# Two fused layers on eight cores: the order of the last blocks and of y loads, the place of the weight copies, and the engine of the first sums

**Profiler page.** The page is one execution under the profiler, slowest core; times in us unless marked ns, Lnnn a source line. Parts: engine busy times, 40 slices in busy tenths (PEclk is TensorE's granted clock), DMA queues, the critical chain, the costliest instruction groups (busy, mean ns, idle before and its releaser), DMA issues.

```text
span 2021.7 us, 25812 instructions; the slowest of 8 cores (2007.0 to 2021.7 us)
## 1 busy us (share of the span) xinstructions
PE 1889.5 (93%) x9050; PEld 862.8 (43%) x9224; DVE 1026.2 (51%) x1513; ACT 554.9 (27%) x782; POOL 168.4 (8%) x321
## 2 busy tenths in 40 slices
PE   6999999999999999999999999997999999999940
PEld 2444444444444444445444444443544444444410
DVE  0684456553455467562355556646234444513458
ACT  3522232221343433321333333322021111112100
POOL 2011110000000000000000000000000000011100
PEclk9999999999999999999999999998999999999975
DMA  9788887886667689974699989999569999855985
GB/s 151 126 138 137 138 175 158 167 183 160 176 211 225 208 182 222 221 143 75 132 199 229 217 186 210 242 247 222 123 146 227 236 237 242 241 155 157 321 294 204
DMA packets 118495, 387.25 MB, mean 192 GB/s; under 512 B 13408, under 2 KB 13408, under 8 KB 118368
## 3 DMA queue, kind: packets, MB, share of 16 engines
q0 software_dynamic: 45648, 170.84, 48.2%
q1 hardware_dynamic: 72720, 214.76, 32.7%
HBM read 390.43 MB, written 122.42 MB: 254 GB/s over the span
## 4 chain that ended last, share of the span: by engine, by line
PE 80%; DMA 10%; DVE 6%; issue 2%; ACT 1%; SPq 0%; POOL 0%; DVEq 0%; ACTq 0%; POOLq 0%
PE P_ L424 74%; DMA zr_<-zd 4%; DMA xr_<-yd 2%; DMA out<-xr_ 2%; PE psE_ L424 1%; DMA U_<-xT 1%; PE P_ L375 1%; PE P_ L435 1%; DMA yd<-xr_ 1%; DVE U_ L609 1%; DVE xr_ L609 1%; PE psM_ L460 1%; DVE U_ L600 1%; PE psM_ L391 1%; DVE U_ L598 1%
## 5 line engine op out<-in xcount | busy, mean ns | idle before, releaser
L424 PE MATMUL P_<-U_,w_ 128*128 128x512 bf16 x7840 | 1746.8, 380 | 13.1 <-DMA w_<-wF 2.9
L424 PEld LDWEIGHTS P_<-U_,w_ 128*128 128x128 bf16 x8000 | 784.1, 98 | 953.7 <-issue 16.3
L548 DVE TENSOR_TENSOR accS_<-accS_,zst_ 128x512 f32<-128x512 f32 x186 | 128.4, 690 | 382.6 <-ACT sqe_ L809 381.7
L808 ACT ACTIVATE zst_<-P_,bis 128x512 bf16<-128x512 f32 x192 | 131.3, 684 | 490.1 <-PE P_ L424 360.0
L598 DVE TENSOR_TENSOR zr_<-zr_,mb_ 128x1024 bf16<-128x1024 bf16 x96 | 66.2, 690 | 234.6 <-DMA zr_<-zd 233.6
L809 ACT ACTIVATE sqe_<-P_,bis 128x512 bf16<-128x512 f32 x256 | 174.4, 681 | 0.0
L561 DVE TENSOR_TENSOR accQ_<-accQ_,sqe_ 128x512 f32<-128x512 f32 x248 | 169.6, 684 | 0.0
L853 ACT CAST U_<-xr_ 128x1024 bf16<-128x1024 f32 x64 | 66.9, 1045 | 362.9 <-DVE xr_ L609 362.9
L808 ACT ACTIVATE U_<-P_,bis 128x512 bf16<-128x512 f32 x64 | 44.0, 687 | 379.4 <-PE P_ L435 269.4
L609 DVE TENSOR_TENSOR xr_<-xr_,zr_ 128x1024 f32<-128x1024 f32 x96 | 117.7, 1226 | 17.3 <-DVE zr_ L600 17.3
L905 POOL DMA_DIRECT2D w_<-wF x104 | 55.1, 530 | 714.1 <-PE P_ L424 298.7
(11 more groups left out here) (80 smaller groups left out, 545.4 us busy)
## 6 DMA issues: line engine op xcount, KB each, us to landing
w_<-wF POOLq DMA_DIRECT2D x104, 544.0 KB, 9.9
w_<-wA POOLq DMA_DIRECT2D x96, 512.0 KB, 8.7
xr_<-xT SPq DMA_DIRECT2D x64, 512.0 KB, 11.2
yd<-xr_ SPq DMA_DIRECT2D x64, 512.0 KB, 9.0
w_<-wsF POOLq DMA_DIRECT2D x48, 544.0 KB, 4.6
zd<-zst_ SPq DMA_DIRECT2D x96, 256.0 KB, 9.0
zr_<-zd SPq DMA_DIRECT2D x96, 256.0 KB, 11.6
xr_<-yd SPq DMA_DIRECT2D x48, 512.0 KB, 9.6
```

The source lines that it names most:

```text
L424: m = t.matmul(bank[:], wt[:, q * 128:(q + 1) * 128], col(U[c], k), start=(k == 0), stop=(k == KT - 1 and kind != "F"))
L548: held(v.tensor_add(tgt, tgt, src))
L808: a.activation(z, P[n % 4][:], AF.Identity, bias=b)
```

**Old kernel.**

- time, median of 3 runs (lowest to highest): 2121.45 us (2017.11 to 2379.25)
- the profiled execution, time: 2023.51 us
- its span, slowest core (all cores): 2021.7 us (2007.0 to 2021.7)
- TensorE busy: 1889.5 us (93%), 9050 matmuls
- VectorE busy: 1026.2 us (51%)
- ScalarE busy: 554.9 us (27%)
- HBM: 254 GB/s over the span
- TensorE's waits in all for `w_<-wA` / `w_<-wF`: 16.0 us / 2.9 us
- TensorE's waits for VectorE's `sqb_` (statistics of the end): 28.3 us and 11.1 us

**Computes.**

```python
def layernorm(x): return (x - mean(x)) / sqrt(var(x) + 1e-5)     # over 4096 features
x = x + layernorm(layernorm(x) @ W.T + b)                        # W: 4096 x 4096
h = layernorm(x)
p = softmax(h @ W_router.T)                                      # 8 experts, top 2, renormalised
t = einsum('td,erd->ter', h, lora_A)                             # rank 16
lora = einsum('ter,eor,te->to', t, lora_B, w) * 2.0
out = x + layernorm(h @ W_base.T + b_base + lora)
```

**Patch.** It makes four edits. `HEAD = True`: the sums of chunk 0's raw x are accumulated on VectorE in f32 and reduced by one f32 matmul, and the square sums follow the raw matmuls two groups later. `COPY_AT`: in stage 2 the twelve blocks whose bf16 goes to DRAM are no longer the last twelve but those at steps 0, 1, 12, 13 and 24 to 31. `JOINT`: in stage 3 blocks 30 and 31 are loaded once; chunk 2 takes both, then chunk 3 takes both, and chunk 3's blocks 20 to 29 follow, so the stage has 42 steps in place of 44. `early_in`: chunk 3's early y loads begin only after chunk 2's twelfth group, two per step and then four, where they began with its first group, one per step and then three; chunk 2's last pass begins at the step that holds chunk 3's joint blocks. `ASTORE` is False, so what hangs on it does nothing; those lines are left out below.

```diff
...
 SCR_A = 16
 SCR_F = 12
 FOLD = True
+COPY_AT = (0, 6, 12, 13, 14, 15)
 HILO = True
 PRE = True
-HEAD = False
+HEAD = True
 LAG = 2 if HEAD else 0
 PA = 12
 FIN_A = PA + 1
...
     plain = list(range(OC))
     stage(0, "A", plain, (0, 1), None)
     stage(1, "A", plain[OC - SCR_A:] + plain[:OC - SCR_A], (2, 3), (0, 1))
-    stage(2, "F", plain, (0, 1), (2, 3))
+    rest = iter(plain[:OC - SCR_F])
+    copied = iter(plain[OC - SCR_F:])
+    stage(2, "F", [next(copied if k // 2 in COPY_AT else rest) for k in plain],
+          (0, 1), (2, 3))
     ls = 0
     for oc in range(OC - SKEW):
         steps.append((3, ls, "F", oc, (2, 3)))
         ls += 1
-    for c in (2, 3):
-        for oc in range(OC - SKEW, OC):
-            steps.append((3, ls, "F", oc, (c,)))
+    for chunks, ocs in (((2,), range(OC - SKEW, OC - 2)), ((2, 3), (OC - 2, OC - 1)),
+                        ((3,), range(OC - SKEW, OC - 2))):
+        for oc in ocs:
+            steps.append((3, ls, "F", oc, chunks))
             ls += 1
     return steps
 
 
 STEPS = build_steps()
 NSTEP = len(STEPS)
+
+JOINT = NSTEP - (SKEW - 2) - 2
 
 
 def build_units():
...
             pairs = [(i, 0), (i, 1)]
         if FOLD and i in (2, 3):
             pairs = [(i - 2, 2), (i - 2, 3)]
+        if i in (JOINT, JOINT + 1):
+            pairs = [(2 + i - JOINT, OC - 2), (2 + i - JOINT, OC - 1)]
         for c, o in pairs:
             k = place.get((kind, c), 0)
             place[(kind, c)] = k + 1
...
 
 
 UNITS, UNIT_OF = build_units()
-POS = {(st[0], o): u[3] for st, us in zip(STEPS, UNITS) for u in us for o in (u[2],)}
+POS = {(st[0], u[1], u[2]): u[3] for st, us in zip(STEPS, UNITS) for u in us}
 UNITS_BY = [sum(len(u) for u in UNITS[:i + 1]) for i in range(NSTEP)]
 H_BY = [sum(1 for st in STEPS[:i + 1] if st[2] == "H") for i in range(NSTEP)]
 FIRST = 2 if FOLD else 0
...
                 return [(b, 4 * (ls - FIN_B) + g) for g in range(4)]
             return []
 
-        END2 = OC
+        END2 = STEPS[JOINT + 1][1]
 
         def outs(ls):
 
...
                 return [(3, 0, 2 * (ls - 1)), (3, 0, 2 * ls - 1)]
             if 9 <= ls <= 16:
                 return [(3, 1, 2 * (ls - 9)), (3, 1, 2 * ls - 17)]
-            if SKEW and ls > END2:
-                g = 2 * (ls - END2 - 1)
+            if ls >= END2:
+                g = 2 * (ls - END2)
                 return [(4, 2, g), (4, 2, g + 1)] if g < NG else []
             return []
 
         def early_in(ls):
 
-            if END2 < ls <= END2 + NG // 2:
-                return [ls - END2 - 1]
-            if END2 + NG // 2 < ls:
-                k = NG // 2 + 3 * (ls - END2 - NG // 2 - 1)
-                return range(k, min(k + 3, NG))
+            if END2 + 5 <= ls <= END2 + 8:
+                k = 2 * (ls - END2 - 5)
+                return [k, k + 1]
+            if END2 + 8 < ls:
+                k = NG // 2 + 4 * (ls - END2 - 9)
+                return range(k, min(k + 4, NG))
             return []
 
         LEFT = []
...
                 if kind == "H":
                     bank = psE[c % 2]
                 else:
-                    n = UNIT_OF[(kind, c, POS[(s, oc)])]
+                    n = UNIT_OF[(kind, c, POS[(s, c, oc)])]
                     bank = P[n % 4]
                     if kh == 0 and n >= 4:
                         t.wait_ge(z_ev, n - 3)
...
                     head_stats(1)
                     half(i, 0, 1)
                     half(i, 1, 1)
+                    continue
+                if i == JOINT:
+                    for no in range(2):
+                        for ii in (JOINT, JOINT + 1):
+                            half(ii, 0, no)
+                            half(ii, 1, no)
+                            if (no, ii) == (1, JOINT):
+                                stats(4, "z", 2)
+                if i in (JOINT, JOINT + 1):
                     continue
                 if FOLD and i in (2, 3):
                     if i == 2:
...
                     t.wait_ge(wx_ok, s)
                     spread_weights(BG[s][0], s, psM[1], False)
                     spread_weights(BG[s][1], s, psM[0], True)
-                if SKEW and s == 3 and ls == END2:
-                    stats(4, "z", 2)
-            if not SKEW:
-                stats(4, "z", 2)
             stats(4, "z", 3)
 
         def vector_program(v):
...
                             v.wait_ge(wer_a, 2 * (s - 1) + c % 2 + 1)
                             v.tensor_mul(hp[c][:], psE[c % 2][:], hp[c][:]).then_inc(hp_ok, 1)
                 else:
-                    if SKEW and ls == END2:
+                    if ls == END2:
                         split(4, "z", 2)
-                    if SKEW and ls == END2 + 1:
                         variance(4, "z", 2)
                         v.wait_ge(ib_ok, LN[(4, "z", 2)] + 1)
                     for ss, c, g in outs(ls):
...
                         ring_y(ss, c, g, ss == 3)
             for n, c, o, k in UNITS[NSTEP - 1]:
                 unit_sums(n, c, o, k, 3)
-            if not SKEW:
-                split(4, "z", 2)
             split(4, "z", 3)
             for ss, c, g in LEFT:
                 if g == 0:
...
                         a.wait_ge(wer_pe, s)
                         a.copy(hp[BG[s][0]][:], psM[1][:]).then_inc(wer_a, 1)
                         a.copy(hp[BG[s][1]][:], psM[0][:]).then_inc(wer_a, 1)
-                elif SKEW and ls == END2 + 1:
+                elif s == 3 and ls == END2:
                     inverse(4, "z", 2)
                 if i >= FIRST:
                     evacuate(i)
-            if not SKEW:
-                inverse(4, "z", 2)
             inverse(4, "z", 3)
 
         def gpsimd_program(g):
...
                             g.wait_ge(w_half, o // 2 + 1 - H_BY[o // 2])
                         elif FOLD and o in (1, 5):
                             g.wait_ge(mm_unit, o + 2)
+                        elif o == 2 * JOINT + 1:
+                            g.wait_ge(mm_unit, UNITS_BY[JOINT] + 1)
                         else:
                             g.wait_ge(mm_unit, UNITS_BY[o // 2])
                     if kind == "H":
```

More of the change, by code:

```diff
@@ L28 @@
 FOLD = True
+COPY_AT = (0, 6, 12, 13, 14, 15)
 HILO = True
+ASTORE = False
 PRE = True
-HEAD = False
+HEAD = True
 LAG = 2 if HEAD else 0
@@ L810, in evacuate @@
                                  bias=b).then_inc(z_ev, 1)
+                    if ASTORE and s < 3 and k % 2 == 1:
+                        a.wait_ge(z_ev, n + 1)
+                        a.dma_start(zd[s // 2, c, oc // 2],
+                                    zst[p][pair % 2][:]).then_inc(z_out[p][pair % 2], 16)
             def square(s, c, g, src):
@@ L854, in scalar_program @@
                             square(s, c, g, xr[r % NX][:])
+                            if ASTORE:
+                                a.wait_ge(bg_a, SQ[(s, c, g)] + 1)
+                                a.dma_start(yd[c, g], xr[r % NX][:]).then_inc(xr_out[r % NX], 16)
                     kind2 = "x" if s == 0 else "y"
@@ L930, in spill @@
                 s = STEPS[i][0]
-                if s == 3:
+                if s == 3 or ASTORE:
                     return
@@ L976, in store @@
             def store(s, c, g):
+                if ASTORE and s < 3:
+                    return
                 y.wait_ge(y_ok, YN[(s, c, g)] + 1)
```

**Predicted.** The prediction took the DMA engines to bound the kernel in the end stage. Gains of 10 us (end), 4 us (head) and 1 us (moved copies), 15 us from about 2018, led to a forecast of 2004 us, range 1989 to 2025 us.

**After the run.** Faster: a run takes 1.4% less time than it did.

The kernel after takes 1993.69 us (median of four runs, 1992.53 to 1994.13). Of the kernel before, the runs of 2017.11 and 2020.68 us are compared; those of 2121.45 and 2379.25 us, over 5% longer, are left out, and so are the runs of the experiments in which the cores of one die showed a lower granted clock and the time was some per cent longer. The ratio of the two kernels is 0.9859, 95% interval 0.9812 to 0.9905: 1.41% faster, 28 us of 2018 by the ratio, where 14 us were forecast. The times themselves differ by 25 us, the spans of the profiled executions by 30.9 us (2021.7 and 1990.8 us); all three are well above the forecast. The spans of the cores, 2007.0 to 2021.7 us before, now lie between 1986.6 and 1990.8 us.

A forecast was written before the change was run, and what follows sets the result against it.

The forecast's parts named there:

- the third term: Middle stages: moving stage 2's weight copies gives only 1 us, since TensorE hardly waits there.
- the opening: First claim: the change acts most in the end stage, where the DMA engines bound the kernel at 340 GB/s.
- The end: Stage 3: two blocks' weights not loaded twice and about four later early loads free 12 us; 10 us counted.
- the rival that priced its lateness at 20 us: End: chunk 3's y arrives too late, its 16 loads queue behind chunk 2, holding its groups by 20 us; no separate chance.
- its other half: Start of stage 2: the spread copies stall TensorE; with chunk 3's late y, the kernel ends near 2030 us.
- The head: Head: two of eight matmuls per group go to idle VectorE; 5 us less an f32 matmul, so 4 us.

**Why the prediction was right in two terms and wrong in the third.**

The forecast was 2004 us, 14 us from 2018, out of three gains that sum to 15 us: 10 us at the end, 4 us in the head, 1 us from the moved copies. Measured were 1993.69 us and a ratio of 0.9859, 28 us of 2018. The time lies inside the stated range of 1989 to 2025 us; the gain is twice the forecast, and its largest part lies where almost none was forecast.

**The main cause of the measured gain is the place of the bf16 weight copies in stage 2.** Moved alone, in the kernel before, they made it 0.88% faster (0.71 to 1.05%), 17.8 us; with all the rest changed and the copies left in their old place the gain was 0.66%, 13.4 us. Half of the copies ran beside the last eight of the second chunk's sixteen groups of y, whose x and z must get through rings of three and of two buffers. A 256 KB load of z took 20.2 us to land, VectorE stood up to 14.43 us for one, its sums of squares came late, and TensorE waited 11.1 us for the statistics of that chunk, and 2.9 us more for weights. After the waits it ran at the lower clock for a while (a mean of 0.91 and 0.74 in the 20 us windows): the two runs of 16 matmuls behind the two longest took 5.30 and 4.31 us, where such runs otherwise take 3.62 us. These 14.0 us of waits and 2.4 us of slow matmuls are 16.4 us. In the kernel after, the loads of z land in 14.7 us, and TensorE loses 2.8 us there, a wait of 1.1 us and 1.7 us in 16 matmuls behind it. The difference, 13.6 us, is most of the 16.6 us by which this part of stage 2 became shorter on the slowest core; the other 3 us were not traced.

Two runs point to the copies' bytes on the DMA engines, and not to the queue that issues them. With copies of 32 KB in place of 544 KB at the old steps and with the old waits, the loads of z landed in 10.1 us and the kernel gained 1.09%, about 2 us of it at most by smaller weight reads in stage 3. With all the bytes issued by GpSimd in place of SyncE, which so had no copy's wait left in its queue, the loads of z landed in 22.8 us and the kernel lost 0.80%. It isn't a full proof: the small copies also shortened SyncE's waits for weights, and why the kernel with the other queue was slower than before stays open. The Trainium skill says in "DMA: Bandwidth & Descriptors", section "Issuing engines are not separate DMA queues", that DMAs issued by different engines end on the same 16 DMA engines and interleave; the traces agree as far as they go, since the change of issuing engine left the loads of z no faster (22.8 against 20.2 us).

**The step that failed** is the third term, "The moved copies I put at 1 us, since TensorE hardly waits in the middle stages": moved alone they gave 17.8 us, since TensorE did wait there, 14.0 us in stage 2. With it fell the opening, that the change acts most in the end stage. The table gave 2.9 us of waits for layer 2's weights and that was taken for all. But the table also held a wait of 11.1 us for VectorE's `sqb_`, and it was placed behind the last block, beside the 28.3 us one, by its name and not by its time. A list of waits over the whole run has no times in it. Limited to 1225 to 1400 us it shows the 11.1 us in the middle of stage 2. The page had the place too: of TensorE's 40 busy digits all from the 2nd to the 38th are 9, but for a 7 in the 28th, 1365 to 1415 us; in the kernel after it is a 9.

**The end: right.** The forecast was that two blocks' weights loaded once and early loads put off would free 12 us, of which 10 would be kept. Chunk 2's pass from first to last add went from 91.9 to 81.9 us, and from the last block of chunk 2 (the 244th of ScalarE's 256 evacuations) to the end it is 11.0 us less on the slowest cores, 9.4 us in the mean of the eight. Chunk 3's last pass still takes 48.3 us, so the y loaded later came in time, and the rival that priced its lateness at 20 us didn't happen. Nor did its other half, that the copies moved to the start of stage 2 stall TensorE there: up to the 161st evacuation stage 2 took 243.6 us, before 243.2. With the copies left in their old place, head and end together gave 13.4 us, where 14 were forecast. How the 10 us divide between the weights and the early loads was not tried.

**The head: right.** Two of eight matmuls per group of chunk 0, taken from TensorE, were forecast to bring 4 us; the 5th evacuation came 3.9 us earlier on the slowest cores, and 2.9 us earlier in the mean of the eight cores. The interval between groups of chunk 1, which kept all its matmuls, is still 1.73 us.

**What to carry to other kernels.**

A wait on the list of waits has to be placed in time before it is written off: here a single wait of 11 us, in a stage in which TensorE looked busy throughout, was the larger part of a gain of 17.8 us. Background copies are worth trying where no ring with few buffers needs its transfers at the same time: here the same bytes cost 17.8 us more in the one place than in the other. To see whether such a copy harms by its bytes or by the queue that issues it, cut its bytes and keep its waits, then keep its bytes and change its queue; the first shortens that queue's waits too, so that neither run is enough alone.

**What was not expected of the hardware.**

The same copies, issued by GpSimd behind its weight loads, made the kernel 0.80% slower than issued by SyncE. GpSimd's waits for the copies, up to 14.17 us ahead of a weight load, don't explain it: they were longer with SyncE (105.6 against 79.3 us from 1225 to 1400 us). The DMA engines were also full at very different rates: 340 GB/s at a share of 1.00 from 1900 to 1920 us, where nothing is cast, and 192 GB/s at a share of 1.00 from 1220 to 1240 us, where weights are read as f32 and cast on the way:

```profile
1220.00:1240.00 20.00, 19.95 (x93) 9.08 (x93) 14.07 (x22) 8.85 (x12) 1.59 (x3) 1.00 1.00 192
```

Both rates are of the kernel before. So a rate that looks low can still be a full engine. The larger part of the difference lies in the weight loads: with nearly the same share of the engines (47.8% and 47.1%), their queue moved 3.23 MB from 1900 to 1920 us and 1.41 MB from 1220 to 1240 us, SyncE's queue 3.56 and 2.43 MB. Whether the cast makes the difference wasn't tried. And in 11 us without a matmul TensorE's granted clock fell to 0.50, its lower level, where it stood from 1370 to 1376 us (a mean of 0.74 over 20 us), with slower matmuls after it. Even behind a wait of 1.1 us, in the kernel after, a run of 16 matmuls took 5.30 in place of 3.62 us. The Trainium skill, in "TensorE: Matmul & The Clock Gate", section "What's actually happening", says that the throttled state is the default and that activity releases it; the trace agrees, with 0.50 in the wait and 1.00 from 1380 us on, when matmuls had run again.
